# Gate layer of a two-part recurrent block: context product at even times, a summed weight for the odd ones

## The edit

The context obeys ctx_t = alpha ctx_{t-1} + y_t, so at an odd time the weight of the context times ctx_t is alpha times the product of the even time before plus that weight times y_t. The change computes the context's product at even times only, in a bank of its own. At even times the weight of y is used as before, at odd times a third weight `wboth`, the sum of the weights of y and of the context. All these matmuls have 256 columns. ScalarE copies the context's product out of PSUM (for chunks 0 and 1 into `th`, once plain and once scaled; for 2 and 3 into `kept`). VectorE adds it to the product with y, ahead of the tanh, which then reads `th` in place of PSUM. The context is split for even times only. VectorE and ScalarE make `wboth` once, ahead of the first tile; the loads of the temporal weights wait for it. To find room, h1 shares a buffer with tr1, h1s and the modulation rows with others.

```diff
+        wboth = sb("wboth", [P, KT, 2, E], F32R)
...
+        h1s = cts[:, 2]
...
+        h1 = tr1
...
-            def gate_of_y(o):
-                for k in range(KT):
-                    split_mm(psA[:, o], cols(wg, k, o), pair(ys, k), k == 0, False)
-
-            def gate_of_ctx(n, o):
+            def ctx_product(n, o):
                 for i, k in enumerate(CTX_ORDER):
                     if o == 0:
                         need(pe, ctx_lo, n * KT + i + 1)
-                    m = split_mm(psA[:, o], cols(wg, KT + k, o), pair(cts, k), False, i == KT - 1)
+                    m = split_mm(ctx_bank(n, o)[:, :HALF], cols(wg, KT + k, o), pair(ctx_even, k), i == 0, i == KT - 1)
+                m.then_inc(q_mm, 1)
+
+            def even_product(n, o):
+                for k in range(KT):
+                    split_mm(gate_bank(n, o)[:, :HALF], cols(wg, k, o), [ys[:, k, h, EVEN] for h in (HI, LO)],
+                             k == 0, k == KT - 1)
+
+            def odd_product(n, o):
+                for k in range(KT):
+                    m = split_mm(gate_bank(n, o)[:, HALF:], cols(wboth, k, o), [ys[:, k, h, ODD] for h in (HI, LO)],
+                                 k == 0, k == KT - 1)
                 m.then_inc(g_mm, 1)
...
             def gate_layer(n):
                 for o in range(KT):
+                    if o == 1:
+                        need(pe, mod_sum, n + 1)
+                    if o >= 2:
+                        need(pe, q_kept, n * KT + o - 1)
+                    ctx_product(n, o)
                     need(pe, ln_centred, (n - 1) * KT + o + 1)
-                    gate_of_y(o)
-                    gate_of_ctx(n, o)
+                    even_product(n, o)
+                    odd_product(n, o)
...
-                    act.activation(cts[:, c, HI], tr0[:, c % 2], ACT.Copy).then_inc(ctx_hi, 1)
+                    act.activation(ctx_even[:, c, HI], tr0[:, c % 2, EVEN], ACT.Copy).then_inc(ctx_hi, 1)
...
+            def keep(n, o):
+
+                need(act, q_mm, n * KT + o + 1)
+                product = ctx_bank(n, o)[:, :HALF]
+                if o < 2:
+                    need(act, sg_lo, n * KT)
+                    act.activation(th[:, o, EVEN], product, ACT.Copy)
+                    act.activation(th[:, o, ODD], product, ACT.Identity, scale=decay[:, 0:1]).then_inc(q_kept, 1)
+                else:
+                    need(act, g_sum, n * KT)
+                    act.activation(kept[:, o - 2], product, ACT.Copy).then_inc(q_kept, 1)
+
+            def gate(n, o):
+                need(act, g_sum, n * KT + o + 1)
+                act.activation(th[:, o % 2], th[:, o % 2], ACT.Tanh, bias=half_b[:, V_BG + o:V_BG + o + 1], scale=0.5)\
+                   .then_inc(g_th, 1)
...
             def gates(n, late_x=None):
...
+                gate(n, 0)
+                keep(n, 2)
+                gate(n, 1)
+                keep(n, 3)
+                split_blend(n, 0)
+                if late_x is not None:
+                    split_x(late_x)
+                gate(n, 2)
+                split_blend(n, 1)
+                gate(n, 3)
+                split_blend(n, 2)
                 split_blend(n, KT - 1)
...
+            def add_ctx(n, o):
+
+                need(dve, g_mm, n * KT + o + 1)
+                need(dve, q_kept, n * KT + o + 1)
+                bank = gate_bank(n, o)
+                if o < 2:
+                    times = th[:, o].rearrange("p (s two) -> p two s", two=2)
+                    dve.tensor_tensor(times, bank.rearrange("p (two s) -> p two s", two=2), times, ALU.add).then_inc(g_sum, 1)
+                else:
+                    need(dve, blended, n * KT + o - 1)
+                    dve.tensor_tensor(th[:, o % 2, EVEN], bank[:, :HALF], kept[:, o - 2], ALU.add)
+                    stt(th[:, o % 2, ODD], kept[:, o - 2], decay[:, 0:1], bank[:, HALF:], ALU.mult, ALU.add)\
+                        .then_inc(g_sum, 1)
...
-                    minus(cts[:, c, LO], tr0[:, c % 2], cts[:, c, HI]).then_inc(ctx_lo, 1)
+                    minus(ctx_even[:, c, LO], tr0[:, c % 2, EVEN], ctx_even[:, c, HI]).then_inc(ctx_lo, 1)
...
                 need(dve, ctx_lo, n * KT + KT)
+                add_ctx(n, 0)
                 for c in range(KT):
...
+                    if c + 1 < KT:
+                        add_ctx(n, c + 1)
                     dve.wait_ge(trace, base + D + D + 1)
                     dve.tensor_tensor(tr0[:, s], tr0[:, s], tr1[:], ALU.add).then_inc(blended, 1)
...
             context(0, (2, 3))
+            add_weights(0)
+            add_weights(1)
+            low_both(0)
+            add_weights(2)
+            low_both(1)
+            add_weights(3)
+            low_both(2)
+            low_both(3)
             x_low(1)
```

More of the change, by code:

```diff
@@ L48 @@
 QUADS = 4
+HALF = N // 2
+EVEN, ODD = slice(0, N, 2), slice(1, N, 2)
 QP = P // QUADS
@@ L85, in build @@
         ys = sb("ys", [P, KT, 2, N], F32R)
-        cts = sb("cts", [P, KT + 2, 2, N], F32R)
-        h1s = sb("h1s", [P, 2, N], F32R)
+        cts = sb("cts", [P, KT, 2, N], F32R)
+        ctx_even = cts[:, 0:2].rearrange("p a h n -> p (a h n)").rearrange("p (c h n) -> p c h n", c=KT, h=2)
+        h1s = cts[:, 2]
         xraw = sb("xraw", [P, KT, N])
@@ L95, in build @@
         tr1 = sb("tr1", [P, N])
-        h1 = sb("h1", [P, N])
-        mod_row = sb("mod_row", [D, N])
+        h1 = tr1
+        mod = sb("mod", [P, D, N])
+        mod_row = mod[0:D, 0]
         mod_low = h1[0:D]
-        mod = sb("mod", [P, D, N])
+        kept = sb("kept", [P, 2, HALF])
         normed = sb("normed", [P, 2, E])
@@ L107, in build @@
         bsubj = sb("bsubj", [P, BATCH, KT])
-        w2wide = sb("w2wide", [P, P])
+        w2wide = mod[:, 0, 0:P]
         unused = sb("unused", [P, 1])
@@ L149, in build @@
         n2_hi, n2_done = sem("n2_hi"), sem("n2_done")
+        both_sum, both_hi, both_lo = sem("both_sum"), sem("both_hi"), sem("both_lo")
         setup = sem("setup")
@@ L165, in build @@
         g_th, gated = sem("g_th"), sem("gated")
+        q_mm, q_kept, g_sum = sem("q_mm"), sem("q_kept"), sem("g_sum")
         trace = sem("trace")
@@ L216, in tr_slot, with gate_bank, ctx_bank @@
         def tr_slot(c):
-            return KT + c if c < 2 else c - 2
+            return c + 2 if c < 2 else c - 2
+        def gate_bank(n, o):
+            return psB[:, LAST_BANK[o]] if isinstance(n, int) and n == TILES - 1 else psA[:, o]
+        def ctx_bank(n, o):
+            if isinstance(n, int) and n == 0:
+                return psB[:, o % 2]
+            if isinstance(n, int) and n == TILES - 1:
+                return psB[:, LAST_BANK[o + 1]] if o + 1 < KT else psA[:, 0]
+            return psB[:, KT - 1 - o % 2]
         @block.sync
@@ L251, in _ @@
             for i in range(AT_TEMP, AT_OUT):
-                sp.wait_ge(w_lo, AT_TEMP if i == AT_OUT - 1 else i - SLOTS + 1)
+                if i == AT_OUT - 1:
+                    sp.wait_ge(both_lo, KT)
+                else:
+                    sp.wait_ge(both_sum, i - AT_TEMP + 1)
                 load_weight(i)
@@ L355, in first_subject_layer, with subject_layer @@
                     split_mm(psB[:, o], cols(wl0, KT - 1, o), pair(xs_sgs, KT - 1), False, True).then_inc(l0_mm, 1)
-            def subject_layer(n):
+            def subject_layer(n, first=False):
                 need(pe, soma_done, n * KT)
+                if first:
+                    need(pe, q_kept, n * KT)
                 for k in range(KT):
@@ L415, in gate_layer @@
                 for o in range(KT):
+                    if o == 1:
[3 more added lines that the diff above has]
+                    ctx_product(n, o)
                     need(pe, ln_centred, (n - 1) * KT + o + 1)
-                    gate_of_y(o)
-                    gate_of_ctx(n, o)
+                    even_product(n, o)
+                    odd_product(n, o)
             def first_gate_layer():
                 weights(AT_G + KT)
-                gate_of_y(0)
-                gate_of_y(1)
+                even_product(0, 0)
+                even_product(0, 1)
                 weights(AT_G + 2 * KT)
-                gate_of_ctx(0, 0)
-                gate_of_ctx(0, 1)
+                pe.wait_ge(soma_done, 1)
+                ctx_product(0, 0)
+                pe.wait_ge(soma_done, 2)
+                ctx_product(0, 1)
+                pe.wait_ge(both_lo, KT)
+                odd_product(0, 0)
+                odd_product(0, 1)
+                pe.wait_ge(q_kept, 1)
+                ctx_product(0, 2)
                 pe.wait_ge(mod_sum, 1)
-                gate_of_y(2)
-                gate_of_ctx(0, 2)
+                even_product(0, 2)
+                odd_product(0, 2)
+                pe.wait_ge(q_kept, 2)
+                ctx_product(0, 3)
                 pe.wait_ge(h1_hi, 1)
-                gate_of_y(3)
-                gate_of_ctx(0, 3)
+                even_product(0, 3)
+                odd_product(0, 3)
```

(95 more changed lines are left out.)

## The program it belongs to

```python
x = x + (einsum('bnh,boh->bno', x, W[subject]) + b[subject])      # subject layer; this is "y" in the kernel
ctx  = causal_ema(x, tau_ctx)                  # ctx_t = alpha * ctx_{t-1} + x_t, along time
wg   = sigmoid(concat([x, ctx]) @ Wg.T + bg)   # gate layer, (1024 -> 512)
gated = x * wg
mod  = 0.5 + sigmoid(gelu(x @ Wn1.T + bn1) @ Wn2.T + bn2)
traces = [causal_ema(gated * mod[..., d], tau_d) for d in (0, 1)]
temporal = sum_d traces[d] * softmax(blend)[d]
gate = sigmoid(temporal @ Wtemp.T + btemp)
soma = gelu(x @ Wsoma.T + bsoma)
out  = x + layernorm((soma * gate) @ Wout.T) * gamma + beta
```

## The kernel as it stood

| what | value |
|---|---|
| time, median of 3 | 560.99 us |
| the profiled execution's own time | 560.62 us |
| its span | 558.4 us |
| PE busy (matmuls) | 553.0 us, 99%, x2450 |
| PEld busy (weight loads, beside the matmuls) | 458.3 us, 82%, x2450 |
| DVE busy | 489.2 us, 88%, x746 |
| ACT busy | 227.2 us, 41%, x383 |
| POOL busy | 76.8 us, 14%, x101 |
| granted TensorE clock, mean | 0.999 |
| chain of waits that ended last | PE 99% |
| DVE busy from 0 to 40 us, and from 40 to 80 us | 31.6 us, 38.5 us |

### Its profile

One profiled execution on the slowest core, in us unless ns is written; L12 is line 12 of the kernel. 1 busy time (PEld: TensorE's weight loads), 2 busy tenths in 40 slices (PEclk: granted clock), 3 DMA queues, 4 the chain that ended last, 5 costly groups with the idle time before them and its releaser, 6 DMA issues.

```text
span 558.4 us, 7059 instructions
## 1 busy us (share of the span) xinstructions
PE 553.0 (99%) x2450; PEld 458.3 (82%) x2450; DVE 489.2 (88%) x746; ACT 227.2 (41%) x383; POOL 76.8 (14%) x101
## 2 busy tenths in 40 slices
PE   9999999999999999999999999999999999999996
PEld 7888888888888888888888888888888888888885
DVE  6799999898998979899897996979969799699976
ACT  6886544213533135341444115441163421623251
POOL 0000023100240004200052000520005100051002
PEclk9999999999999999999999999999999999999999
DMA  7843120413013400243002240021400311005102
GB/s 239 277 135 87 38 76 0 138 27 102 0 40 113 113 0 0 75 150 98 16 1 90 62 113 1 1 113 38 113 0 0 114 38 39 0 1 151 39 0 75
DMA packets 32634, 37.86 MB, mean 68 GB/s; under 512 B 2770, under 2 KB 19666, under 8 KB 32610
## 3 DMA queue, kind: packets, MB, share of 16 engines
q1 hardware_dynamic: 32178, 37.14, 22.1%
q10 hardware_dynamic: 432, 0.41, 0.2%
HBM read 20.73 MB, written 8.42 MB: 52 GB/s over the span
## 4 chain that ended last, share of the span: by engine, by line
PE 99%; POOLq 0%; ACT 0%; DVE 0%; DVEq 0%; issue 0%; POOL 0%
PE psA L324 15%; PE psA L323 15%; PE psA L325 15%; PE psB L325 12%; PE psB L323 12%; PE psB L324 12%; PE psA L500 5%; PE psA L499 5%; PE psA L503 5%; PE psA L587 1%; PE psB L347 1%; PE psB L348 0%; PE psA L531 0%; PE psB L351 0%; PE psA L528 0%; PE psA L527 0%
## 5 line engine op out<-in xcount | busy, mean ns | idle before, releaser
L913 POOL TENSOR_TENSOR res<-res,beta_b 128x512 f32<-128x512 f32 x28 | 51.3, 1863 | 384.7 <-DVE xs_sgs L956 384.7
L1098 DVE TENSOR_TENSOR_SCAN tr<-decay,tr_last,tr 128x512 f32<-128x512 f32 x64 | 78.5, 1269 | 0.0
L712 ACT ACTIVATE cts<-tr 128x512 fp32r<-128x512 f32 x32 | 20.3, 633 | 97.0 <-DVE tr L1105 96.8
L956 DVE TENSOR_TENSOR cts<-tr,cts 128x512 fp32r<-128x512 f32 x64 | 50.5, 792 | 5.6 <-ACT cts L712 5.6
L1034 DVE TENSOR_TENSOR_SCAN tr<-decay,ctx_last,y 128x512 f32<-128x512 f32 x32 | 53.4, 1709 | 0.0
L737 ACT ACTIVATE th<-psA,half_b 128x512 f32<-128x512 f32 x24 | 16.5, 689 | 80.3 <-PE psA L325 80.3
L953 DVE SCALAR_TENSOR_TENSOR tr<-th,blend,mod 128x512 f32<-128x512 f32 x64 | 45.3, 749 | 1.1
L325 PE MATMUL psB<-xs_sgs,wl 128*128 128x512 f32 x116 | 45.1, 389 | 0.0
L323 PE MATMUL psB<-xs_sgs,wl 128*128 128x512 f32 x116 | 45.1, 389 | 0.0
L324 PE MATMUL psB<-xs_sgs,wl 128*128 128x512 f32 x116 | 45.1, 389 | 0.0
L323 PE MATMUL psB<-ys,wsoma 128*128 128x512 f32 x112 | 43.6, 389 | 0.0
(11 more groups left out here) (211 smaller groups left out, 1263.7 us busy)
## 6 DMA issues: line engine op xcount, KB each, us to landing
res<-normed SPq DMA_DIRECT2D x64, 128.0 KB, 2.7
out<-res SPq DMA_DIRECT2D x31, 256.0 KB, 2.0
xraw<-in_x_t SPq DMA_DIRECT2D x7, 1024.0 KB, 5.4
mod<-mod_rows SPq DMA_DIRECT2D x8, 512.0 KB, 3.4
res<-in_w_g SPq DMA_DIRECT2D x4, 256.0 KB, 4.7
res<-in_w_temp SPq DMA_DIRECT2D x4, 256.0 KB, 3.6
xraw<-in_w_out SPq DMA_DIRECT2D x4, 256.0 KB, 3.6
xraw<-in_w_subj SPq DMA_DIRECT2D x1, 1024.0 KB, 5.3
```

What stands on the lines that cost most here:

```text
L712: act.activation(cts[:, tr_slot(c), HI], tr0[:, c % 2], ACT.Copy).then_inc(bl_hi, 1)
L913: pool.tensor_tensor(res[:, j], res[:, j], beta_b[:], ALU.add).then_inc(res_beta, 1)
L956: return dve.tensor_tensor(dst, a, bits(hi), ALU.subtract)
L1098: dve.tensor_tensor_scan(buf, decay[:, 1 + d:2 + d].to_broadcast([P, N]), buf, tr_last[:, d, c:c + 1], ALU.mult, ALU.add).then_inc(trace, 1)
```

## Expected

TensorE bounds the kernel, busy for 99% of the span, but VectorE's loop was expected to limit the gain: 7.5 - 1.5 - 4 + 3 = 5 us, giving 556 us, range 545 to 570.

## Measured

The edit cost 10.7% of the run time.

The changed kernel takes 620.62 us (median of 4 runs, 620.06 to 621.73) against 561.04 us before in the same session: a ratio of 1.107, 95% interval 1.105 to 1.108. It is 59.6 us slower. The profiled execution has a span of 618.0 us against 558.4.

What follows compares the result with a forecast made beforehand.

Steps and rivals of the forecast that it cites:

- the price of the gate layer: Gate layer on TensorE: 144 matmuls of 256 columns at 0.12 us, from 21.8 to about 17.2 us, 4.5 us a tile.
- its sentence on the other side: Slower case: sums or strided operands run slower than the rows, VectorE's loop takes 70 us a tile, about 572 us; slower 0.38.
- VectorE's loop as the limit of a short gate layer: Middle tiles: following VectorE's loop gives 67.0 us against 68.5, 1.5 us gained in each of five, 7.5 us.
- The sums: VectorE, per tile: two at near 0.65 us and two pairs of 256-column operations at about 0.4 each, 2.9 us.
- the round trips to the tanh: Sums ahead of the tanh: an exposed round trip of some 0.8 us for the first chunk, 0.15 for each later one.
- VectorE's two waits for TensorE: One tile's slack: 2.48 us (temporal tanh) goes; most of 2.77 us (next x, behind the soma layer) stays.
- The first tile: Start of the kernel: summed weight on a busy VectorE, with the sums, loses 4 us.
- eight operations of VectorE for the summed weight: Start of the kernel: eight extra operations cost about 5 us of a VectorE busy for 38.5 of 40 us.
- The last tile: End of the kernel: the last tile gains 3 us.
- the tile with the second subject weights: Tile with the second subject weights: VectorE has more work there, 1.5 us of loss.

## Afterwards

### Why the prediction was wrong

The forecast was 556 us against 561, faster, with a range of 545 to 570 us; the kernel takes 620.6.

**The step that failed: the price of the gate layer.** The prediction took 0.12 us for a matmul of 256 columns from the last output layer of the kernel before, and got 17.2 us for the gate layer in place of 21.8. That price holds for columns that lie next to each other. Two thirds of the new matmuls read every other column of y, and these take 0.227 us, as much as 512 contiguous columns; the layer takes 27.5 us, 5.74 us more than before by this pace, in each of eight tiles: 45.9 of the 59.6 us. This is the main cause of the measured outcome: TensorE pays twice for a column when it reads every other one. It is shown twice: reading contiguous halves of each tile instead (the gate is then formed of other times) brought the pace back to 0.12 us and the kernel from 620.6 to 584.3 us, and reading the 512 columns of the kernel before as evens and odds, with nothing else changed, took 0.454 us for 0.227 and the kernel from 560.8 to 637.1 us (one run). The prediction did name strided operands, but only in its sentence on the other side, and priced them at 572 us, by VectorE's loop; for TensorE it had no row with a strided operand, and should have said so. On VectorE, where it looked for the price of the stride, none shows: the low part of 256 alternate columns took 0.40 to 0.43 us (the third one of tile 5 took 1.40, and 1.68 at 512 contiguous columns in the kernel before), a product of 256 contiguous ones in the kernel before 0.42, and the sum that interleaves 512 columns 0.69 us, as the contiguous low part of 512.

**VectorE's loop as the limit of a short gate layer: right in kind, 1.6 us a tile too short.** The prediction expected that VectorE's chain would keep 3 of the 4.5 us that the shorter gate layer saves a tile, and put the middle tile at 67.0 us. With contiguous halves the gate layer took 17.27 us, as it had forecast, and the tile 68.6 us, against 68.45 before. The sums cost what was forecast: 0.69 us for 0.65, and 0.43 + 0.47 for two times 0.4; the round trips to the tanh took 0.80 and 0.19 us for 0.8 and 0.15; and of VectorE's two waits for TensorE the one for the temporal tanh (2.48 us) is gone and the other stays, at 3.3 us for 2.77, all as forecast. What the prediction left out is TensorE's clock: while TensorE waits 2.47 us for the first soma gate it is idle, a thing that the kernel before never had, and afterwards 7 matmuls start 0.43 us apart for 0.23 (granted clock 0.50 while they run); the output layer takes 12.6 us for 10.88. These 1.7 us lie on the chain that ended last and are about what the forecast lacks; that they are the reason is read from the trace, not shown by a run of its own. In the changed kernel with its strided reads this doesn't happen in the middle tiles: the slow gate layer leaves TensorE a pause of some 0.24 us, and the output layer takes 11.03 us there.

**The first tile: forecast at 4 us of loss, 8.4 us beyond the slow matmuls in the changed kernel, and 15 us with contiguous halves.** The prediction counted eight operations of VectorE for the summed weight, and the sums. With the summed weight alone left out, the first tile got 3.4 us shorter and the kernel took 616.9 us. The rest stands in the trace as waits of VectorE: for the split of x, which ScalarE does behind the copies of the context's product (4.63 us once the summed weight is gone), and for a blended chunk behind three output weights (2.8 us). That these waits make up the rest is read from the trace, not shown by a run. In the changed kernel TensorE then waited 2.75 us for the last tanh and ran 13 matmuls at half its pace (0.43 us for 0.227).

**The last tile and the tile with the second subject weights.** The last tile was to gain 3 us; in the changed kernel its gate layer lost 5.8, and with contiguous halves the tile still took 2.3 us longer than before, its temporal layer 15.6 us for 10.9. The forecast loss of 1.5 us in the tile that brings in the second subject weights was 2.5 us with contiguous halves.

So of the changed kernel's loss about 46 us are the pace of the strided reads, some 8 the first tile, and the remaining 5 are spread over the tile with the second weights and small waits. Contiguous reads gave back only 36.3 us, since other waits then set the time: the kernel with them still lost 23.5 us. Its middle tiles gained nothing, and its first two tiles lost about 19 us. Leaving out the summed weight as well brought it to 578.1 us; which operations cause what is left was not tested one by one.

### What to carry to other kernels

A matmul's price is taken from rows with the same access pattern, not only the same number of columns: when a change picks every second column, look for a row that reads that way, and where there is none, count every group of four neighbouring columns that is touched as four: an estimate that fits what these runs paid (256 columns: 0.227 us as singles or pairs, 0.117 as groups of four). Where an operand must be thinned out, do it in the pass that writes it anyway, as this change did for the context, whose matmuls kept the pace of 0.12 us. And cutting TensorE's work in this kernel, whose VectorE was busy for 88% of the span before the change, bought nothing in the middle tiles: with contiguous halves the gate layer took 17.27 us for 21.76 and the tile 68.6 for 68.45. It opened pauses, and after some of them, as those of 2.47 and 2.75 us, TensorE ran at half its pace (0.43 us for 0.227) for 7 and 13 matmuls.

### What the runs showed of the hardware

From one start to the next, a matmul that reads 256 columns of its moving operand in fp32r took: contiguous 0.12 us, alternate groups of four 0.117, alternate pairs 0.227, alternate columns 0.227; 512 columns as evens and odds 0.454 against 0.227 contiguous. The starts show the price of each pattern, not what makes it.

Pauses of 2.47 us (contiguous halves) and 2.75 us (the changed kernel) on TensorE were followed by 7 and 13 matmuls of 512 columns at 0.43 us (granted clock 0.50) before the pace came back to 0.227. The length of the pause alone doesn't tell: with contiguous halves a pause of 2.80 us in the second tile was followed by matmuls at the full pace (granted clock 1.00), and with alternate pairs one of 0.90 us by eight at 0.43 us (granted clock 0.50). In the kernel before TensorE had no wait but that of 0.8 us at its start, and its granted clock was 0.999.
